# The middle turns of a gated cross-attention block, written out on every engine instead of looped

### What does this kernel compute?

```python
x = x + tanh(g_xattn) * attention(layernorm(x), ctx, ctx, w_q, w_k, w_v, w_out, mask)   # 32 heads, 8 key groups
x = x + tanh(g_ffn) * ffn(layernorm(x), gate_w, gate_b, w1, b1, w2, b2)
# attention: q, k, v projections; masked softmax(q k / 4) v; output projection
# ffn, per expert e: act_e(h @ w1[e] + b1[e]) @ w2[e] + b2[e], act = tanh, gelu, silu;
#   gate = softmax([h, ratio of mean |h|] @ gate_w + gate_b), the best two experts by row 0 of a batch
```

### Which lines change?

The loop over the middle turns becomes a loop of the program that writes the instructions, so that turns 2 to 6 (1 to 5 on SyncE) are written out. D is then a plain number, and every count to wait for is a constant. The branch around the general path, with that path's own loop over the windows, stands in each written-out turn; the work of a turn and its order are as they were.

```diff
@@ over_turns, used by TensorE, VectorE, ScalarE and GpSimd
         body(Turn("lead", -1))
         body(Turn("first", 0))
         body(Turn("mid", 1, second=True))
-        with eng.Fori(2, DUOS - 1) as D:
+        for D in range(2, DUOS - 1):
             body(Turn("mid", D))
         body(Turn("last", DUOS - 1))
         body(Turn("tail", DUOS))
@@ SyncE
             body(Turn("lead", -1))
             body(Turn("first", 0))
-            with sp.Fori(1, DUOS - 2) as D:
+            for D in range(1, DUOS - 2):
                 body(Turn("mid", D))
             body(Turn("mid", DUOS - 2), ahead=False)
             body(Turn("last", DUOS - 1), ahead=False)
```

### What does the profiler show before the change?

How to read it: one execution, slowest core, us unless ns; L and a number is a source line. 1 busy time by engine, 2 the same in 40 slices (tenths; PEclk the granted TensorE clock), 3 DMA queues, 4 the chain that set the end, 5 groups by cost and what they waited for, 6 DMA issues and landing times.

```text
span 473.6 us, 9945 instructions
## 1 busy us (share of the span) xinstructions
PE 435.3 (92%) x3437; PEld 356.9 (75%) x3437; DVE 326.5 (69%) x824; ACT 251.3 (53%) x477; POOL 195.9 (41%) x280
## 2 busy tenths in 40 slices
PE   2597889899998999999999999999999999899995
PEld 1495679785797868996799769986799669765962
DVE  6658759589893756766594947576694859385682
ACT  4464654994458505782359424880469326723620
POOL 6314032203770247405651445405840557055284
PEclk9999899999998999999999999999999999999999
DMA  8599010110032001220031003100020002000101
GB/s 278 162 356 267 11 41 24 32 19 0 1 102 48 4 1 31 70 46 0 1 100 44 3 0 84 51 13 0 1 78 7 1 0 79 4 2 0 42 0 39
DMA packets 19684, 24.18 MB, mean 51 GB/s; under 512 B 12120, under 2 KB 12344, under 8 KB 19112
## 3 DMA queue, kind: packets, MB, share of 16 engines
q1 hardware_dynamic: 19192, 17.22, 13.4%
q10 hardware_dynamic: 432, 6.30, 3.4%
HBM read 19.31 MB, written 3.67 MB: 49 GB/s over the span
## 4 chain that ended last, share of the span: by engine, by line
PE 65%; DVE 11%; issue 8%; POOL 5%; ACT 4%; SPq 3%; DMA 2%; DVEq 1%; POOLq 0%; ACTq 0%
PE bank L1448 18%; PE bank L1450 18%; PE bank L1449 18%; DVE w_slots L929 3%; SPq L468 2%; PE bank L1457 2%; PE bank L1478 2%; PE bank L1464 2%; PE bank L1427 2%; DMA VB<-v_sb 1%; DVE hT L1162 1%; POOL b_sum L609 1%; DVE top L1044 1%; POOL b_part L603 1%; PE bank L1484 1%
## 5 line engine op out<-in xcount | busy, mean ns | idle before, releaser
L1448 PE MATMUL bank<-hT,w_slots 128*128 128x224 f16 x384 | 100.6, 262 | 1.9 <-issue 1.9
L1449 PE MATMUL bank<-hT,w_slots 128*128 128x224 f16 x384 | 100.5, 262 | 0.0
L1450 PE MATMUL bank<-hT,w_slots 128*128 128x224 f16 x384 | 100.4, 261 | 0.0
L1448 PE MATMUL bank<-w_slots,act 128*112 128x512 f16 x192 | 72.9, 380 | 0.0
L1450 PE MATMUL bank<-w_slots,act 128*112 128x512 f16 x192 | 72.8, 379 | 0.0
L1449 PE MATMUL bank<-w_slots,act 128*112 128x512 f16 x192 | 72.8, 379 | 0.0
L878 ACT ACTIVATE h<-x,ln_r 112x512 f32<-112x512 f32 x16 | 13.0, 814 | 102.0 <-POOL ln_r L640 102.0
L603 POOL TENSOR_TENSOR b_sum<-b_sb,coef 112x512 f32<-112x512 f32 x16 | 17.0, 1063 | 113.2 <-DVE coef L1079 113.2
L616 POOL TENSOR_TENSOR probs<-probs,sum_rec 112x512 f32<-112x512 f32 x32 | 32.6, 1048 | 43.9 <-DVE sum_rec L1055 43.9
L609 POOL TENSOR_TENSOR b_sum<-b_sum,b_part 112x512 f32<-112x512 f32 x32 | 43.1, 1346 | 2.5
L1448 PEld LDWEIGHTS bank<-hT,w_slots 128*128 128x128 f16 x384 | 39.2, 102 | 2.8 <-issue 2.2
(11 more groups left out here) (229 smaller groups left out, 1007.7 us busy)
## 6 DMA issues: line engine op xcount, KB each, us to landing
w_slots<-w ACTq DMA_DIRECT2D x2, 3072.0 KB, 11.4
x_sb<-x SPq DMA_DIRECT2D x8, 448.0 KB, 3.7
xr<-x SPq DMA_DIRECT2D x8, 448.0 KB, 5.1
out<-y SPq DMA_DIRECT2D x7, 448.0 KB, 3.2
ctx_sb<-ctx_rows SPq DMA_DIRECT2D x32, 64.0 KB, 3.4
VB<-v_sb SPq DMA_DIRECT2D x128, 4.0 KB, 1.8
w_slots<-wq SPq DMA_DIRECT2D x1, 1024.0 KB, 6.4
w_slots<-wo SPq DMA_DIRECT2D x1, 1024.0 KB, 8.9
```

The costliest lines, as they stand in the source:

```text
L1448: t.matmul(dst, left(0), right(0), start=i == 0, stop=False)
L1449: t.matmul(dst, left(0), right(1), start=False, stop=False)
L1450: last = t.matmul(dst, left(1), right(0), start=False, stop=i == len(pairs) - 1)
```

### How long did it take before?

| | |
|---|---|
| median of 3 runs | 476.18 us (474.39 to 478.75) |
| the profiled execution | 475.58 us, its span 473.6 us |
| PE busy | 435.3 us (92%) |
| DVE busy | 326.5 us (69%) |
| ACT busy | 251.3 us (53%) |
| POOL busy | 195.9 us (41%) |
| granted TensorE clock, mean | 0.98 |
| chain that ended last | PE 65%, DVE 11%, issue 8%, POOL 5%, ACT 4% |

### What was expected?

TensorE, busy 92% of the span, was taken to bound the middle turns. Per turn 2.3 + 1.6 - 0.6 us; totals of +12.4 us, or +5 us without the clock's fall, were weighed to +10 us: 486 us, range 478 to 490 us.

### What happened to the run time?

Change in run time: +2.0%.

The changed kernel took 485.94 us (median of 4 runs, 484.18 to 488.12) against 477.12 us for the kernel before (median of 4 as well, one more than stood above): a ratio of 1.0203, 95% interval 1.0157 to 1.0249. It is slower by about 9.7 us. Its profiled run has a span of 485.7 us, 12.1 us above the 473.6 us of before.

The account below looks back on a forecast made before the run.

Parts of the forecast that it names:

- The gaps: TensorE at the branch around the general path, written-out turns 3 to 6: four more gaps, 2.3 us per turn.
- The clock: TensorE behind each new gap: granted clock at 0.50 (1.2 GHz) for 3.17 us, costing about 1.6 us more per turn.
- The back edge: VectorE's late start at the loop's back edge goes, and TensorE's 0.56 us wait for hT with it: -0.6 us per turn.
- The sum: Turns 3 to 6 together: +10 us, weighed between +12.4 us and, without the clock's fall, +5 us.
- my full estimate: Each of turns 3 to 6: 2.3 + 1.6 - 0.6 = +3.3 us; comparing turns 2 and 3 gave 3.1 us.
- my lower one: Turns 3 to 6 without the clock's fall: 4 x (1.9 - 0.6) = +5 us.
- The way to the other side: Straight code fetched ahead, gaps vanish or hide; only back edges' 4 x 0.6 us and register work go: about 473.5 us.

### Why was the prediction right, and where it was only nearly so?

**Main cause.** In each written-out turn TensorE jumps over a long path that is not taken, 129 products and a loop, to code that it meets for the first time. In turns 3 to 6 it stood still there for 2.3 to 2.4 us, with the fall of the clock behind two of these gaps. In the loop only the first pass paid this; later passes showed no gap at the same branch. So writing out turns 3 to 6 made four more gaps, and turns 3 to 6 took 10.1 us longer: 9.9 us of gaps and 3.3 us of lower clock, less 3.3 us that the back edges of the other engines had cost. With TensorE alone written out it took 484.82 us, and 471.96 us with all engines but TensorE. With the branch taken out of TensorE's stream, the written-out kernel took 465.6 us instead of 485.9; with the branch kept over an empty body, 465.55 us; with the long body kept but its loop removed, 484.5 us; with half the body, 466.7 us. So neither the branch instruction nor the writing-out by itself costs the time, but a far target at a first visit.

That the wait is for instructions is read from the loads beside it; no run changed the loads alone. These are the queue's lines for turn 3 (packets, MB, share of 16 engines), of the looped kernel, then of the changed one:

```profile
q14 instruction: 5, 0.04, 0.3%
```

```profile
q8 instruction: 5, 0.08, 0.7%
q14 instruction: 3, 0.02, 0.2%
```

Queue q8 carried 21 packets in both kernels with TensorE looped and 41 in both with TensorE alone or everything written out, so it feeds TensorE. A looped turn of TensorE loads nothing after its first pass, and a written-out one loads 16 KB five times. Each gap ends about 1.5 us after such a load has landed. In the trace of the changed kernel (us from the start):

| turn | load on q8 | TensorE idle | from landing to the next product |
|---|---|---|---|
| 3 | 201.79 to 203.19 | 202.39 to 204.69 | 1.50 |
| 4 | 255.80 to 256.73 | 255.95 to 258.29 | 1.56 |
| 5 | 311.10 to 312.05 | 311.21 to 313.61 | 1.56 |
| 6 | 365.81 to 367.20 | 366.42 to 368.78 | 1.58 |

In the kernel before it was 1.48 us in turn 2 and 1.66 us in the last turn. A gap is thus the load, 0.9 to 1.4 us long, of which TensorE's last products cover a part, and 1.5 to 1.6 us behind it. The loads alone are harmless: without the branch three of them come in a turn of 51.22 us. The Trainium skill, page "Runtime: NRT & Kernel Launch", section "Instruction fetch mechanics", says that prefetch is purely sequential and that a taken branch whose target is outside the window held forces a fetch before execution goes on; the gaps with a far target and none with a near one agree. The same section gives this as one reason why kernels prefer full unrolling. Here the measurement decides otherwise: the unrolled kernel is 2.0% slower, because the looped turns of the kernel before loaded nothing for TensorE and the unrolling left the branches in place.

**The gaps.** I said four more gaps of 2.3 us, as turn 2, the loop's first pass, had one. Right: they were 2.30, 2.34, 2.40 and 2.36 us, with 0.5 us more behind the last.

**The clock.** I added 1.6 us a turn for a fall to 1.2 GHz behind the gap, and gave the total a discount because behind the gap of the last turn it had not fallen. It fell in two of the four turns: a turn with a gap alone took 53.6 us and one with both 55.2 us, so a fall costs 1.6 to 1.7 us. The size was right. What decides in how many turns it falls stays open, as the gaps were alike. With TensorE alone written out there was one fall in those turns.

**The back edge.** I subtracted 0.6 us a turn, TensorE's wait for hT, the rows that VectorE hands it after a late start. The term was too small: with all engines but TensorE written out, a turn fell from 52.0 to 51.23 us, 0.8 us, and the kernel took 471.96 us, 4.5 us less than before (3.3 us of the 3.8 us between the traces lie in turns 3 to 6). In the looped turn 3 VectorE started 1.65 us late, and more of that reached TensorE than its wait shows.

**The sum.** I forecast +10 us to 486 us; the median is 485.94 us, +9.7 us by the ratio. That it is so close is in part luck: +10 us was a value between two sums, one with the clock falling in all four turns and one with it falling in none, and it fell in two. In the traces the four turns grew by 10.1 us, 2.5 us each, against my full estimate of 3.1 to 3.3 us and my lower one of 1.3 us. The lower one was too low: turn 3, with a gap and no fall, grew by 1.6 us, since its gap was 2.3 us and not the 1.9 us that I had taken from the last turn. The span grew by 2 us more ahead of turn 2, where the granted clock was lower. I take that for variation between executions: the written-out kernel whose skipped body had no loop began to turn the rows of h in turn 2 at 126.93 us, earlier than the kernel before (127.34 us), while the changed kernel did it at 129.37 us.

**The way to the other side.** I named as the way to 473.5 us that straight code is fetched ahead well enough. It is true of straight code: without the branch it ran at 51.23 us a turn without a gap. It failed at the jump over the long path.

### What carries over to other kernels?

Before unrolling a loop, look in the trace at its first pass and at written-out copies of its body: a gap "<- issue" that only they show was here paid once by the loop and once per copy by the unrolled code. Unroll engine by engine, by what each one's back edge costs the bounding engine: here writing out every engine but TensorE gained 1.2%, and writing out TensorE lost 1.7%. A long path under a branch costs time though it never runs, here 20 us of 486 us, so keep it short or out of the way of unrolled copies.

### What did the runs show that I had not expected?

- TensorE's loop was free: a looped turn with register counts and a back edge took 51.23 us, to the hundredth what straight code with constants took (51.23 us), while a back edge made VectorE 1.65 us late. The instruction loads fit the difference. Queue q8 loaded nothing for TensorE in a looped turn. Queue q14, which serves other engines, loaded 8 KB five times in turn 3 and three times once the others were written out; in the looped turn 3 one load landed at 181.92 us, and VectorE's first reduction began 1.55 us later, at 183.47 us. That this load is VectorE's was not tested.
- The branch already cost the kernel before much: the written-out kernel without it, or with an empty body, is 2.6% faster than the kernel before, not only faster than the changed one. Of the 8.5 us between the traces of the kernel before and of the one without the branch, 3.9 us lie in turn 2 (55.15 to 51.23 us, the gap of 2.32 us and the fall of the clock), 3.3 us in turns 3 to 6 (the back edges of the other engines), and 1.8 us behind them, with the gap of 1.87 us in the last turn. The gap of 1.73 us in the first turn gave nothing back: without it TensorE waits a little later for OT, the attention outputs that VectorE turns over to it,

```profile
54.83 0.40 PE L1448 MATMUL bank<-w_slots,OT 128*112 128x512 f16 x1 [1.90 <-DVE OT L1131]
```

  and turns h in turn 2 at 127.88 us instead of 127.34 us.
- There is something between no gap and a full one: 60 products under the branch left gaps of 0.89 and 0.63 us in two of the eight turns that hold the branch, while 129 (with no loop among them) gave gaps of 1.1 to 2.6 us in seven.
